# Predict: a wait ahead of TensorE's last jump, one ScalarE tile moved, three dummy products removed

## The chip, the cores and the metric

The kernel runs on one core of a Trainium2 chip. The metric is the device time of one execution in microseconds (us); lower is better. The core's engines run side by side and meet at semaphores: TensorE (PE; PEld are its weight loads), VectorE (DVE), ScalarE (ACT), GpSimd (POOL) and SyncE (SP), which issues most transfers. A name with a q (PEq, SPq) is the engine's sequencer.

## The reference

A transformer block with modulated layer norms, in float32. B = 2 batches, T = 512 tokens, C = 256 channels, 16 heads of 16, 704 hidden units.

```
mod = (silu(c) @ wmod).reshape(2, 6, 1, 256)
sa, ca, ga, sb, cb, gb = mod's six parts; ga, gb kept at least 0.25 from zero
h   = layernorm(x) * (1 + ca) + sa
q, k = elu(h Wq^T) + 1, elu(h Wk^T) + 1; v = h Wv^T
out = q (k^T v) / (q . sum k + 1e-6), per head
x   = x + ga * (out Wo^T)
h   = layernorm(x) * (1 + cb) + sb
x   = x + gb * down(silu(gate(h)) * up(h))
```

gate, up and down are integer weights, less 128 and times a scale for each row.

## The kernel before, in words

Each engine has one hand-written list of instructions, and semaphores order the lists against each other. A token tile is 128 tokens by 256 channels; there are 8, four to a batch. To keep float32 accuracy, each projection is a sum of three products of rounded parts: high by high, low by high, high by low.

**The start, TensorE's list (lines 1100 to 1120).** TensorE first runs dummy products, `warm_up(n)` at line 1090: n products of a tile of ones with itself, whose result nothing reads. Each is two rows of the trace. `WARM_UP` (line 45) holds the four counts, 5, 6, 1, 2. Five come at the very start. Then the row silu(c) is transposed (line 1104), six more follow, and TensorE waits for the modulation's operands: `cs_ready` and the transfer of wmod (line 1107). Then come the modulation's products (line 908), Wk's four transposes (`kv_weight(0)`, line 900), the transpose of the modulation (line 915), one dummy, Wv's four transposes (`kv_weight(1)`), two dummies whose last one marks the bank `warm` as filled, and `h_transposed(0, 0)` (line 930): eight transposes that turn the first batch's normalised tiles xn, two for each of tiles 0 to 3, in that order. Tiles 0 to 2 are VectorE's (`xn_tiles`, line 314, gives 3), tile 3 is ScalarE's. Wq's transposes follow, and then the first K and V projection (`kv_project_together`, line 948, first rows at line 953), which waits for both engines' halves of act_hi and for the high halves of Wk and Wv.

**The start, the other engines.** VectorE makes the statistics of batch 0, GpSimd the reciprocal root (line 407), VectorE neg_mean (line 628), three xn tiles (line 631), the modulation's copy (lines 674 and 675), and, from the turned xn, its half of act_hi (line 644) and then the low halves of Wk and Wv (line 663). ScalarE's list (line 544 on) copies the modulation rows (line 464), rounds Wk's high half out of the bank (`hi_of`, line 472), makes xn tile 3 (`normalise`, line 500, which waits for neg_mean), rounds Wv's high half, and makes its half of act_hi (line 508) and h_full (line 512). GpSimd makes the low half of act_hi from these (line 422), and later the feed-forward weights less 128 (line 414). All inputs are transferred by a list of SyncE (lines 356 to 377), in a fixed order.

**The end.** TensorE reads a counter on the chip (line 1179) and branches: `pe.If(wide < 1)` runs `ffn(False)`, the side taken here, and the `Else` side, which lies between it and the end of the program, runs `ffn(True)` with additional products. `ffn` ends with the last down projection (lines 1080 to 1088). For each finished tile VectorE scales the bank (line 803) and, in the second batch, adds the residual (line 806), which increments `y_ready[1]`; in the first batch GpSimd adds it and increments `y_ready[0]`. For every tile SyncE waits for the increment and issues the store (line 384), and at last waits for all stores. After its list each engine drains, and all meet in closing semaphores (shown under line 107).

Of the kernel before, what the change touches and what calls it, by code (L numbers as in the profile page):

```python
# [25 lines left out]
NT = T // P  # L26
# [15 lines left out]
EXACT = 2.0 ** 12  # L42
NUM = P + HPC
FFN_FILL = range(0, 2), range(2, 6), range(6, NPIECE)
WARM_UP = 5, 6, 1, 2
H_LOW_AT = 2
H1_AT = 2
BANKS = 8
# [53 lines left out]
def adaln_block(nc, x, Wq, Wk, Wv, Wo, wq_gate, s_gate, wq_up, s_up, wq_down, s_down, c, wmod, out):  # L102
# [4 lines left out]
    with ctx:  # L107
# [3 lines left out]
        def sem(name):  # L111
            return ctx.enter_context(nc.semaphore(name))
# [68 lines left out]
        def wkv_part(buf, w):  # L181

            return buf[:, :, w * C:(w + 1) * C]
# [34 lines left out]
        def ps(*name):  # L218
            return bank[place[name][0]]

        def wait_filled(eng, *name):
            i, nth = place[name]
            eng.wait_ge(filled[i], nth)

        def fills(ins, *name):
            ins.then_inc(filled[place[name][0]], 1)
# [65 lines left out]
        y_ready = [sem("y_ready_pool"), sem("y_ready_vector")]  # L292
# [21 lines left out]
        def xn_tiles(norm, b):  # L314

            return 3 if (norm, b) == (0, 0) else NT // 2
# [139 lines left out]
        def _(act):  # L456
# [4 lines left out]
            def mod_rows_out(part):  # L461

                act.wait_ge(mod_rows_filled, part + 1)
                act.activation(mod_rows[:, part, :], ps("mod", part)[:, 0:P], ACT.Copy).then_inc(mod_rows_copied, 1)

            def hi_of(ready, to, *use):

                wait_filled(act, *use)
                src = ps(*use)[:, :]
                if len(to.shape) == 3:  # L470
                    src = src.rearrange("p (a n) -> p a n", a=to.shape[1])
                return act.activation(to, src, ACT.Copy).then_inc(ready, 1)
# [23 lines left out]
            def normalise(norm, b):  # L496

                act.wait_ge(neg_mean_ready, norm * B + b + 1)
                for n in range(b * NT + xn_tiles(norm, b), (b + 1) * NT):
                    act.activation(xn[:, n, :], x_tok[:, n, :], ACT.Identity, bias=neg_mean[:, n:n + 1],  # L500
                                   scale=rstd[:, n:n + 1]).then_inc(xn_ready[1], 1)
# [40 lines left out]
                hi_of(ffn_hi_ready, ffn_T(ffn_hi, j), "ffnT", j)  # L542

            mod_rows_out(0)
            hi_of(w_hi_ready, wkv_part(wkv_hi, 0), "wkvT", 0)
            normalise(0, 0)
            hi_of(w_hi_ready, wkv_part(wkv_hi, 1), "wkvT", 1)
            h_out(0, 0)
            hi_of(w_hi_ready, wq_hi, "wqT", 0)
# [336 lines left out]
        def _(pe):  # L886
# [25 lines left out]
            def modulation_turned(part):  # L912

                pe.wait_ge(mod_rows_copied, part + 1)
                fills(pe.transpose(ps("mod", part)[:, P:2 * P], mod_rows[:, part, :], ident[:]), "mod", part)

            def h_transposed(norm, b, some=range(NT)):
                if 0 in some:
                    for k in range(KC):
                        wait_free(pe, "hT", norm, b, k)  # L920
                earlier = [divmod(i, B) for i in range(norm * B + b)]
                ours = xn_tiles(norm, b)
                for t in some:

                    if t < ours:
                        pe.wait_ge(xn_ready[0], sum(xn_tiles(*e) for e in earlier) + t + 1)
                    else:
                        pe.wait_ge(xn_ready[1], sum(NT - xn_tiles(*e) for e in earlier) + t - ours + 1)
                    for k in range(KC):
                        last = pe.transpose(ps("hT", norm, b, k)[:, t * P:(t + 1) * P],  # L930
                                            xn[:, b * NT + t, k * P:(k + 1) * P], ident[:])
                        if t == NT - 1:
                            fills(last, "hT", norm, b, k)
# [122 lines left out]
            def ffn(with_low):  # L1056
# [24 lines left out]
                for t, m in early + [(t, m) for t in range(NT) for m in range(MC) if (t, m) not in early]:  # L1081
# [5 lines left out]
                    if m == MC - 1:  # L1087
                        fills(last, "down", 1, t)

            def warm_up(products):  # L1090
                for _ in range(products):
                    last = pe.matmul(ps("warm", 0)[:, 0:P], ones[:], ones[:], start=True, stop=True)  # L1092
                return last

            def kv_weight(w):
                pe.wait_ge(w_in[1 + w], 16)
                fills(transposed(("wkvT", w), [w_nat[:, 1 + w, o, k * P:(k + 1) * P] for k in range(KC) for o in range(KC)]),
                      "wkvT", w)

            pe.wait_ge(ones_ready, 1)  # L1100
            warm_up(WARM_UP[0])
            pe.wait_ge(const_ready, 4)
            pe.wait_ge(cs_rows_ready, 1)
            pe.transpose(ps("mod", 0)[:, P:P + B * KC], cs_rows[:], ident[0:B * KC, 0:B * KC]).then_inc(cs_turned, 1)
            warm_up(WARM_UP[1])
            pe.wait_ge(cs_ready, 1)
            pe.wait_ge(wm_in[0], 16)
            modulation(0, range(SA, GA))
            kv_weight(0)
            modulation_turned(0)  # L1110
            warm_up(WARM_UP[2])
            kv_weight(1)
            fills(warm_up(WARM_UP[3]), "warm", 0)
            h_transposed(0, 0)
            pe.wait_ge(w_in[0], 16)
            fills(transposed(("wqT", 0), [w_nat[:, 0, o, k * P:(k + 1) * P] for k in range(KC) for o in range(KC)]), "wqT", 0)
# [93 lines left out]
```

## Time and profile before

| what | value |
|---|---|
| time, three runs | 90.82, 90.77, 88.14 us (median 90.77) |
| the profiled execution, its own time | 88.41 us |
| its span, first to last instruction | 86.6 us |
| TensorE busy | 80.7 us (93%) |
| VectorE busy | 65.0 us (75%) |
| ScalarE busy | 54.6 us (63%) |
| GpSimd busy | 23.8 us (28%) |
| granted TensorE clock, mean | 1.000 |

Times in the profile count from the start of the span. A busy engine is one that executes; waiting, jumping and issuing transfers are not counted. The time of an execution is longer than the span, by what happens ahead of the first and after the last instruction of the kernel.

### The profile page before, as it was taken

The numbers are of one execution on the slowest core, as the hardware profiler recorded it, in microseconds if no ns is written. First come the engines' busy times: TensorE is split into PE (matmuls) and PEld (weight loads), VectorE is DVE, ScalarE is ACT, GpSimd is POOL, SyncE is SP. The second block draws the span as 40 slices with busy tenths as digits, with TensorE's granted clock in tenths as the row PEclk, the third lists the DMA queues.
The fourth block names the chain that finished last, engine by engine and source line by source line (L and its number), as shares of the span: only waits on it lengthen the run. The fifth ranks groups of instructions, "written<-read, shape, count | busy, mean of one in ns | idle before, by whom it ended". The sixth has DMA issues, their size and how long they took to land. (4 is left out here: it accounts for less than half of the span.)

```text
span 86.6 us, 1583 instructions
## 1 busy us (share of the span) xinstructions
PE 80.7 (93%) x550; PEld 70.9 (82%) x550; DVE 65.0 (75%) x162; ACT 54.6 (63%) x109; POOL 23.8 (28%) x37
## 2 busy tenths in 40 slices
PE   4979799999999999999999999999999999999950
PEld 4868688878789899899998798888888988999940
DVE  2085499869797649699999697669998898648770
ACT  3305790998574889969498995596878670452000
POOL 5004060945999500000013061200700004230300
PEclk9999999999999999999999999999999999999999
DMA  1999999991000000000000000000000001201134
GB/s 29 305 346 403 413 360 306 320 248 8 0 0 4 0 4 8 0 0 0 0 0 0 8 0 0 0 0 0 0 4 0 8 0 42 80 18 43 61 126 132
DMA packets 6849, 7.08 MB, mean 82 GB/s; under 512 B 2356, under 2 KB 5816, under 8 KB 6840
## 3 DMA queue, kind: packets, MB, share of 16 engines
q1 hardware_dynamic: 6832, 6.96, 25.3%
q8 instruction: 6, 0.10, 0.5%
q14 instruction: 3, 0.02, 0.1%
q10 hardware_dynamic: 8, 0.00, 0.0%
HBM read 5.91 MB, written 1.05 MB: 80 GB/s over the span
## 5 line engine op out<-in xcount | busy, mean ns | idle before, releaser
L1044 PE MATMUL bank<-act_hi,ffn_hi 128*128 128x512 f32 x44 | 13.5, 395 | 0.0
L1044 PE MATMUL bank<-act_lo,ffn_hi 128*128 128x512 f32 x44 | 13.4, 393 | 0.0
L784 DVE SCALAR_TENSOR_TENSOR inc_ring<-bank,suT,exp_ring 128x512 f32<-128x512 f32 (+1 forms) x12 | 9.0, 750 | 4.3 <-ACT exp_ring L532 2.0
L532 ACT ACTIVATE exp_ring<-bank,sgT 128x512 f32<-128x512 f32 (+1 forms) x12 | 8.0, 680 | 5.2 <-PE bank L1044 5.2
L407 POOL TENSOR_TENSOR rstd<-var_eps,neg_half 128x4 f32<-128x4 f32 x4 | 4.1, 1017 | 24.6 <-DVE var_eps L621 24.6
L422 POOL TENSOR_TENSOR act_lo<-h_full,act_hi 128x512 fp32r<-128x512 f32 x4 | 6.0, 1493 | 16.0 <-ACT h_full L512 16.0
L1044 PEld LDWEIGHTS bank<-act_lo,ffn_hi 128*128 128x128 f32 x44 | 8.3, 188 | 1.8
L539 ACT ACTIVATE work<-inc_ring 128x512 fp32r<-128x512 f32 (+1 forms) x12 | 7.5, 628 | 3.2 <-DVE inc_ring L784 3.2
L482 ACT ACTIVATE exp_ring<-bank 128x256 f32<-128x256 f32 (+1 forms) x12 | 5.6, 463 | 5.6 <-PE bank L961 2.3
L1044 PEld LDWEIGHTS bank<-act_hi,ffn_hi 128*128 128x128 f32 x44 | 7.9, 189 | 1.4
L890 PE MATMUL bank<-work,act_hi 128*128 128x256 f32 (+1 forms) x40 | 7.8, 305 | 0.2 <-issue 0.2
L428 POOL TENSOR_TENSOR qT<-qT,x_tok 128x256 f32<-128x256 f32 x4 | 3.0, 739 | 15.0 <-DVE qT L803 15.0
L794 DVE TENSOR_TENSOR work<-inc_ring,work 128x512 fp32r<-128x512 f32 x10 | 7.1, 707 | 0.0
L1092 PE MATMUL bank<-ones 128*128 128x128 f32 x28 | 5.6, 361 | 1.1 <-DVE ones L599 1.1
L414 POOL TENSOR_SCALAR work<-w_int 128x512 fp32r<-128x512 int32 x9 | 6.5, 744 | 0.5 <-DMA w_int<-in_L_ffn_wq_up 0.5
L890 PEld LDWEIGHTS bank<-work,act_hi 128*128 128x128 f32 x40 | 5.9, 188 | 0.8 <-issue 0.4
L612 DVE BATCH_NORM_STATS2 stats<-x_tok 128x6 f32<-128x256 f32 x16 | 5.8, 415 | 0.4 <-DMA x_tok<-in_L_attn_x 0.3
L1074 PEld LDWEIGHTS bank<-ffn_hi,work 128*128 128x128 f32 x44 | 5.8, 191 | 0.3
L702 DVE SCALAR_TENSOR_TENSOR k_tok<-exp_ring,inc_ring 128x256 f32<-128x256 f32 x8 | 4.8, 615 | 1.6 <-ACT inc_ring L483 1.6
L1074 PE MATMUL bank<-ffn_hi,work 128*128 128x256 f32 x44 | 5.9, 283 | 0.0
L1092 PEld LDWEIGHTS bank<-ones 128*128 128x128 f32 x28 | 5.0, 266 | 1.1 <-DVE ones L599 1.1
L1085 PE MATMUL bank<-ffn_hi,work 128*128 128x256 f32 x44 | 5.6, 285 | 0.0
(100 smaller groups left out, 174.9 us busy)
## 6 DMA issues: line engine op xcount, KB each, us to landing
x_tok<-in_L_attn_x SPq DMA_DIRECT2D x2, 512.0 KB, 5.0
wm<-in_L_wmod SPq DMA_DIRECT2D x1, 1024.0 KB, 8.5
out<-qT SPq DMA_DIRECT2D x8, 128.0 KB, 1.9
w_int<-in_L_ffn_wq_down SPq DMA_DIRECT2D x1, 704.0 KB, 9.2
w_int<-in_L_ffn_wq_gate SPq DMA_DIRECT2D x1, 640.0 KB, 10.4
w_int<-in_L_ffn_wq_up SPq DMA_DIRECT2D x1, 640.0 KB, 9.6
wm<-in_L_wmod SPq DMA_DIRECT2D x1, 512.0 KB, 5.0
w_nat<-in_L_attn_Wk SPq DMA_DIRECT2D x1, 256.0 KB, 5.2
```

What stands on the lines that cost most here:

```text
L414: pool.tensor_scalar(nat_blocks(ffn_nat, j), nat_blocks(w_int, j), -float(ZERO_POINT), 1.0, ALU.add, ALU.mult).then_inc(ffn_nat_ready, 1)
L422: pool.tensor_tensor(act_lo[:, 0, b * T:(b + 1) * T], h_full[:, 0, :], act_hi[:, 0, b * T:(b + 1) * T].bitcast(F32), ALU.subtract).then_in ...
L482: act.activation(exp_ring[:, i % RING, 0:width], src, ACT.Exp).then_inc(exp_ready, 1)
L532: last = act.activation(silu_ring[r, i % RING, :], ps("gate", b, m)[r, :], ACT.Silu, scale=sgT[r, m:m + 1])
L539: act.activation(gu_hi[b][r, m, :], gu_ring[r, (b * MC + m) % RING, :], ACT.Copy).then_inc(gu_hi_ready, 1)
L612: dve.bn_stats(stats[:, n, :], x_tok[:, n, :]).then_inc(bn_done, 1)
L784: last = dve.scalar_tensor_tensor(gu_ring[r, i % RING, :], up, suT[r, m:m + 1], silu_ring[r, i % RING, :], ALU.mult, ALU.mult)
L794: dve.tensor_tensor(gu_lo[b][:, m, :], gu_ring[:, i % RING, :], gu_hi[b][:, m, :].bitcast(F32), ALU.subtract).then_inc(gu_lo_ready, 1)
L890: last = pe.matmul(dst, lhsT, rhs, start=i == 0, stop=i == len(pairs) - 1)
L1044: last = pe.matmul(ps(name, b, m)[:, :], up_weight(weight, names.index(name), k, m), act[:, k, tok], start=step is steps[0], stop=step is ...
L1074: last = pe.matmul(ps("down", 0, t)[:, 0:C], lhsT, rhs, start=(i, j) == (0, 0), stop=i == MC - 1 and j == with_low)
L1092: last = pe.matmul(ps("warm", 0)[:, 0:P], ones[:], ones[:], start=True, stop=True)
```

## The change

Three edits. The second group of dummy products goes from 6 to 5, and the fourth group (two products, behind Wv's transposes) is gone; the third (one product, ahead of Wv's transposes) now marks the bank `warm` as filled. ScalarE makes its xn tile ahead of Wk's high half instead of behind it. And at the end of `ffn`, on either side of the branch, TensorE's sequencer waits until VectorE has finished the last sum of the second batch, `y_ready[1] >= 4`, so that the jump out of the branch comes after it.

```diff
-WARM_UP = 5, 6, 1, 2
+WARM_UP = 5, 5, 1
...
             mod_rows_out(0)
+            normalise(0, 0)
             hi_of(w_hi_ready, wkv_part(wkv_hi, 0), "wkvT", 0)
-            normalise(0, 0)
             hi_of(w_hi_ready, wkv_part(wkv_hi, 1), "wkvT", 1)
             h_out(0, 0)
...
                     if m == MC - 1:
                         fills(last, "down", 1, t)
 
+                pe.wait_ge(y_ready[1], NT)
+
...
             kv_weight(0)
             modulation_turned(0)
-            warm_up(WARM_UP[2])
+            fills(warm_up(WARM_UP[2]), "warm", 0)
             kv_weight(1)
-            fills(warm_up(WARM_UP[3]), "warm", 0)
             h_transposed(0, 0)
```

## Rows read from the trace of the kernel before

**Rows 1.** The chain that ended last: start us, us, what.
```profile
77.88 5.48 PE bank L1085 x44
...
83.38 0.44 DVE qT L803
...
83.84 0.42 DVE qT L806
```

**Rows 2.** Line 384, the stores: count, duration ns min/median/max, first and last start us.
```profile
L384 SPq DMA_DIRECT2D out<-qT x8: 332/333/878, 72.4 to 84.3; - x8
...
DMA to landing us min/median/max: 1.8/1.9/2.9
```

**Rows 3.** Line 107, the kernel's end, same columns.
```profile
L107 PEldq DRAIN  x1: 68/68/68, 85.1 to 85.1; - x1
L107 SPq COMPARE_BRANCH  x1: 33/33/33, 86.2 to 86.2; - x1
L107 SPq DRAIN  x1: 7/7/7, 86.3 to 86.3; - x1
```

**Rows 4.** Line 1184, TensorE's branch, same columns.
```profile
L1184 PEldq COMPARE_BRANCH  x2: 92/2047/4002, 49.3 to 81.0; - x2
```

**Rows 5.** Stretches: us, engines' busy time, granted clock, DMA share, GB/s.
```profile
11.00:46.00 35.00, 35.00 (x259) 30.60 (x259) 29.63 (x80) 27.11 (x65) 14.19 (x17) 1.00 0.28 76
46.00:49.00 3.00, 2.58 (x24) 2.15 (x23) 2.14 (x9) 2.57 (x6) 0.23 (x1) 1.00 0.02 5
49.00:83.00 34.00, 34.00 (x205) 30.11 (x205) 27.32 (x54) 20.19 (x33) 6.91 (x7) 1.00 0.06 20
```

**Rows 6.** Timeline of TensorE, 1 to 11 us: start us, us, rows merged.
```profile
1.10 2.50 PE L1092 MATMUL bank<-ones 128*128 128x128 f32 x10 [1.10 <-DVE ones L599]
...
3.19 0.42 PE L1092 MATMUL bank<-ones 128*128 128x128 f32 x1
...
3.73 2.12 PE L1092 MATMUL bank<-ones 128*128 128x128 f32 x12
6.34 0.65 PE L908 MATMUL bank<-wm,cs_wide 128*32 128x128 f32 x16 [0.49 <-DMA wm<-in_L_wmod]
6.96 0.66 PE L900 MATMUL bank<-ident,w_nat 128*128 128x128 f32 x4
...
7.79 0.60 PE L900 MATMUL bank<-ident,w_nat 128*128 128x128 f32 x4
8.22 0.61 PE L1092 MATMUL bank<-ones 128*128 128x128 f32 x4
8.67 1.04 PE L930 MATMUL bank<-ident,xn 128*128 128x128 f32 x8
...
10.77 0.70 PE L953 MATMUL bank<-work,act_hi 128*128 128x512 f32 x2 [0.63 <-DVE act_hi L644]
```

**Rows 7.** Timeline of VectorE, 6 to 11 us.
```profile
7.41 0.16 DVE L628 SCALAR_TENSOR_TENSOR neg_mean<-mean_var,rstd 128x4 f32<-128x4 f32 x1 [1.15 <-POOL rstd L407]
7.48 1.05 DVE L631 TENSOR_SCALAR xn<-x_tok,mean_var,rstd 128x256 f32<-128x256 f32 x3
...
9.82 0.81 DVE L644 TENSOR_SCALAR act_hi<-bank,modT 128x512 fp32r<-128x512 f32 x1 [1.14 <-PE bank L930]
```

**Rows 8.** Timeline of ScalarE, 6 to 11 us.
```profile
7.65 0.60 ACT L472 ACTIVATE work<-bank 128x512 fp32r<-128x512 f32 x1 [0.33 <-PE bank L900]
8.15 0.59 ACT L500 ACTIVATE xn<-x_tok,neg_mean,rstd 128x256 f32<-128x256 f32 x1
8.64 0.59 ACT L472 ACTIVATE work<-bank 128x512 fp32r<-128x512 f32 x1
9.70 0.78 ACT L508 ACTIVATE act_hi<-bank,modT 128x512 fp32r<-128x512 f32 x1 [0.47 <-PE bank L930]
```

**Rows 9.** Timeline of GpSimd, 20 to 21 us.
```profile
20.41 1.73 POOL L422 TENSOR_TENSOR act_lo<-h_full,act_hi 128x512 fp32r<-128x512 f32 x1 [1.64 <-ACT h_full L512]
```

**Rows 10.** DMA queues: packets, MB, share of 16 engines.
```profile
q8 instruction: 6, 0.10, 0.5%
```

## The prediction

> **What bounds the kernel now.** I read the busy table first (TensorE at 93% of the span), then the chain that ended last, then the view of line 107, where all engines leave the kernel, and last the timelines of the first 11 us.
>
> The chain says that the end belongs to TensorE: 44 products of the last down projection, then one scaling and one sum of VectorE, which ends at 83.84 + 0.42 = 84.26 [rows 1]. The reader should see that this chain stops 2.3 us short of the span's 86.6. The remainder is the last store: issued at 84.3, landed 1.9 us later [rows 2], so that SyncE leaves its wait at 86.2, drains at 86.3, and the closing semaphores end the span 0.25 later [rows 3].
>
> TensorE has a part in this that the busy table can't show. Its sequencer takes the jump out of the true side of the `If` at 81.0, while 2.3 us of products still stand in the queue, and the jump lasts 4.0 us [rows 4]. It is over at 85.0, and TensorE's drain follows at 85.1 [rows 3]. SyncE is later than that by 1.2 us, so today the jump is free: it lies beside the last products, the last sum and the last store.
>
> Between 11 and 83 us TensorE is busy for all but 0.42 us, and that gap (46 to 49) lies ahead of the second norm's transposes, whose input VectorE makes from TensorE's own sums [rows 5]. So a start of the products that comes earlier travels to the end, as long as no transfer holds it.
>
> **The start: dummy products.** A dummy product is two rows of line 1092. Ten of them in the first batch start 0.23 apart (1.10 to 3.19), the four at 8.22 only 0.45 / 4 = 0.11 apart [rows 6]. The granted clock is shown as 1.00 in the long stretches [rows 5]; the rows' pace says that the first batch ran at the lower of the two levels (1.2 GHz) and those at 8.22 at the higher (2.4 GHz).
>
> One dummy leaves the second batch, 12 rows that start at 3.73 and end at 5.85. Next on TensorE are the modulation's products at 6.34, which waited 0.49 for wmod's transfer [rows 6]. Nothing comes earlier; the gap grows from 0.49 to about 0.7 (two rows at 0.11). Value: 0.
>
> The four rows at 8.22 go as well. They stand between Wv's transposes (7.79, four rows, last start 8.11) and the first turned xn at 8.67. Without them the transposes could start 0.45 earlier, at 8.22. They need their inputs: VectorE's three xn tiles run from 7.48 to 8.53 [rows 7], so tiles 0 and 1 are there by about 8.2, and tile 2 at 8.53. From an end on VectorE to TensorE's start it is 10.77 - (9.82 + 0.81) = 0.14 [rows 6, 7]. Tile 2's pair therefore starts at 8.53 + 0.14 = 8.67 instead of 8.67 + 4 x 0.11 = 9.11, and at the latest 0.07 after that. Tile 3 follows at about 8.92. Gain: 0.37 to 0.44. I take 0.37, since the pair of tile 1 may also start a little late. Bounds: 0.45 if nothing waits, 0 if ScalarE's tile is late; below 0 only through the clock (a rival).
>
> **The start: ScalarE's order.** ScalarE makes Wk's high half at 7.65, xn tile 3 at 8.15 (ends 8.74), and Wv's high half from 8.64 to 9.23 [rows 8]. Moved first, tile 3 waits for neg_mean, which VectorE ends at 7.57 [rows 7]; Wk's transposes, for which ScalarE waits today, end at 6.96 + 0.66 = 7.62 [rows 6]. So the new wait ends as early as the old one: tile 3 runs at about 7.65 and ends at 8.24. Queued behind it are Wk's high half (now 8.15 to 8.75), Wv's at 8.64 as before, and ScalarE's act_hi and h_full. Wk's high half is first needed by the products at 10.77, and these waited for VectorE's act_hi [rows 6, 7], so its 0.5 us are covered. If the cover went, the price would be those 0.5. What the swap buys is small: unswapped, tile 3 would be there at 8.74 + 0.14 = 8.88, just ahead of the 8.92 at which it is now wanted. It is insurance, value 0 to 0.05, and 0 in the sum.
>
> Then act_hi moves: VectorE's from 9.82 to 9.45 (it waited 1.14 for the transposes), ScalarE's from 9.70 to 9.33, which is after Wv's high half ends at 9.23 [rows 7, 8]. The first projection starts at 10.40 instead of 10.77. Further on, GpSimd waits for transfers of weights that don't move; but what TensorE needs of GpSimd next, act_lo at 20.41, waited 1.64 for ScalarE [rows 9], so the 0.37 is not lost there. I carry 0.37 to the end.
>
> **The end: the wait.** TensorE's sequencer now stands on the semaphore of VectorE's fourth sum until 84.26 - 0.37 = 83.89. Queued behind the wait are the jump, TensorE's drain and its part of the closing semaphores, and every engine waits for the last. No product stands behind it, so the queue of products is not held. From the end of a sum to a store's issue it is 84.3 - 84.26 = 0.04 [rows 1, 2]; I take the same for TensorE, so the jump starts at 83.93 instead of 81.0.
>
> How long does the jump last there? Two rows price it. Line 1184 has a compare and branch of 0.09 (the test that enters the true side) and one of 4.00 (the jump out of it) [rows 4]. The second is the very instruction that is moved; I take 4.00. A middle estimate: queue 8 moved six instruction packets of 0.10 MB / 6 = 16 KB each, 0.5% of 16 x 86.6 us, or 1.15 each [rows 10]; a store needs at least 1.8 from issue to landing [rows 2]; with half of that as its way there and back, one bare fetch is about 2.1. Ends kept: 0.09 and 4.0, with 2.1 between.
>
> By the Trainium skill (Runtime: NRT & Kernel Launch, section Instruction fetch mechanics) a taken branch to a target outside the instruction memory's window must fetch the target's page by DMA before execution goes on; the 4.00 of the jump beside the 0.09 of the test agrees, and the rule speaks against this change. The Trainium skill (Advanced Engine Details and Errata, section Control Flow Timing) prices a compare and branch at about 108 ns; the test's 92 ns agrees and the jump's 4002 ns doesn't. By that figure the jump would cost nothing and the time would be the first rival's 88.0.
>
> **The sum.** Jump from 83.93 to 87.93. Drain: 85.1 - 85.0 and its 0.07, about 0.15. Closing semaphores: from SyncE's drain at 86.3 to the span's end, 0.25. End at 88.3, against 86.6: +1.7. SyncE would be done at 86.2 - 0.37, two us sooner than that, so the last store is no longer what is late; the jump is. The profiled execution took 88.41, 1.8 more than its span; with the same 1.8 the forecast is 90.1. The run profiled lies near the lowest of the three (88.14), 2.4 below their median of 90.77; no row says what the others have more, so the sum stands against 88.41.
>
> **Rivals.**
> 1. The other side, not slower: the jump, begun after the queue has drained, is short enough to hide beside the last store. The point of decision is its length: SyncE's drain comes 86.3 - 84.3 = 2.0 after the wait ends, so up to about 1.9 the jump is covered. Then only the start counts: 88.41 - 0.37 = 88.0. For it: the 0.09 row, and the estimate of 2.1, close to cover; a fetch that began at 81.0 shared the transfer engines with the last stores, one of which took 0.88 to issue instead of 0.33 [rows 2]. Against it: the last two stores are just as near in the new place, and 4.00 is nearly twice a bare fetch, which no store's landing reaches (2.9 at most).
> 2. What follows the span needs TensorE too: the jump ends 2.9 later than today (87.9 against 85.0), and if the 1.8 around the span hang on TensorE's instructions rather than on the last semaphore, all of it counts: 88.41 + 2.9 = 91.3. For it: no row shows what fills the 1.8, and what TensorE runs past the jump comes by the same queue 8 [rows 10]. Against: today the jump ends 1.5 before the span's end, so the last semaphore is the nearer cause.
> 3. The clock: three dummies fewer, and TensorE is granted the lower level somewhere before 10.4. Price by the rows at either level: 0.23 - 0.11 = 0.12 for each of the 23 small rows from 6.96 on that stay (12 for Wk, Wv and Wq, 8 for xn, the turned modulation, one dummy of two), 2.8, less the 0.6 to 1.6 that TensorE waits there anyway or that isn't on the path (Wq's): 1.2 to 2. Time 91.3 to 92.1. Against: the second batch still has ten rows, and the gap grows by 0.2 alone.
>
> That the edit doesn't do what it says I give little: a wait on a constant that the last sum reaches can only hold the jump.
>
> **Chances.** Forecast 0.50 (own range 89.5 to 90.6: jump 3.5 to 4.3, gain 0.2 to 0.45); rival 1, 0.24; rival 2, 0.14; rival 3, 0.07; the rest 0.05. The likeliest time is 90.1. The range reaches from 87.9, to hold rival 1, to 91.6, to hold rival 2 and the lower half of rival 3. About 2% is what a measurement of this kernel can tell from no change: 86.6 and 90.2 here. The forecast lies on that upper edge, so it gives 0.26 to "same" and 0.24 to "slower"; rival 1 gives 0.22 to "same" and 0.02 to "faster"; rivals 2 and 3 give 0.21 to "slower"; the rest is shared. Together: faster 0.04, same 0.50, slower 0.46.
>
> **What would show it.** The first turned xn at 8.2 and the first projection at about 10.4. The jump's row at about 83.9, 4.0 long, TensorE's drain at 88, behind SyncE's. The forecast is wrong if the jump's row is under 2 us, if the span's end still follows SyncE's drain, or if TensorE's small rows are 0.2 apart after 6.3.

## The result, and the profile after

The changed kernel takes 89.97 us (median of ten executions, 89.48 to 90.54), the kernel before 89.15 (ten, 88.14 to 91.29). The ratio is 1.0151, with a 95% interval from 1.0106 to 1.0196: slower by 1.5%. It leaves out executions over 1.5% above the fastest of their kernel, which are four of the ten of the kernel before and none of the changed kernel's; over all ten the medians differ by 0.9%, and the means by 0.4 us, which the spread of the kernel before would hide. The profiled executions took 89.78 and 88.41, with spans of 88.0 and 86.6.

The jump first: line 1185 of the changed kernel (1184 before) with count, duration ns min/median/max, first and last start.

```profile
L1185 PEldq COMPARE_BRANCH  x2: 92/1947/3802, 48.8 to 83.8; - x2
```

It begins at 83.8, just behind the last sum (83.38 + 0.42 in the chain that ended last), and takes 3.80. It took 4.00 in [rows 4].

Then line 107, the kernel's end, same columns:

```profile
L107 SPq COMPARE_BRANCH  x1: 33/33/33, 87.4 to 87.4; - x1
L107 SPq DRAIN  x1: 7/7/7, 87.6 to 87.6; - x1
L107 PEldq DRAIN  x1: 68/68/68, 87.7 to 87.7; - x1
```

TensorE's drain, which was 1.2 ahead of SyncE's in [rows 3], is now the last. But the reader should see SyncE's row above it: SyncE leaves its wait for the stores at 87.4, only 0.3 ahead of TensorE, where the prediction had it two us earlier. The stores, line 384, say why:

```profile
L384 SPq DMA_DIRECT2D out<-qT x8: 332/332/360, 72.0 to 83.8; - x8
...
DMA to landing us min/median/max: 1.8/1.8/3.6
```

The last one, issued at 83.8 and landed at 87.4, needed 3.6 instead of the 1.9 of [rows 2]. So two things end late and nearly together: the jump, and the store beside it.

The trace's DMA packets say what holds the store. Stretches of the end: us, engines' busy time, granted clock, and, as the last two figures, DMA share and GB/s, where a packet counts in the stretch in which it starts:

```profile
83.80:85.25 1.45, 0.00 (x0) 0.00 (x0) 0.00 (x0) 0.00 (x0) 0.00 (x0) 1.00 0.38 119
85.25:86.20 0.95, 0.00 (x0) 0.00 (x0) 0.00 (x0) 0.00 (x0) 0.00 (x0) 1.00 0.00 0
86.20:87.00 0.80, 0.00 (x0) 0.00 (x0) 0.00 (x0) 0.00 (x0) 0.00 (x0) 1.00 0.06 10
```

One 16 KB packet of queue 8, which carries instructions, starts 0.97 after the jump, at 84.81, and takes 1.41, to 86.22. The store's packets stop at 85.17, and the last nine follow from 86.20, one behind the other. A store signals its landing in sixteen parts: fifteen signals come by 85.66, the sixteenth at 87.42. So one sixteenth of the store stands behind the instruction packet.

At the start, TensorE's timeline:

```profile
7.74 0.60 PE L900 MATMUL bank<-ident,w_nat 128*128 128x128 f32 x4
8.18 1.04 PE L930 MATMUL bank<-ident,xn 128*128 128x128 f32 x8
9.05 0.60 PE L900 MATMUL bank<-ident,w_nat 128*128 128x128 f32 x4
10.28 1.16 PE L953 MATMUL bank<-work,act_hi 128*128 128x512 f32 x4 [0.63 <-DVE act_hi L644]
```

The turned xn follow Wv's transposes without a gap, and the first projection comes at 10.28 instead of 10.77 [rows 6]. From Wv's transposes on, which leaves out when the transfers came, it is 10.28 - 7.74 = 2.54 against 2.98: 0.44 shorter. VectorE and ScalarE, from their timelines:

```profile
7.26 1.05 DVE L631 TENSOR_SCALAR xn<-x_tok,mean_var,rstd 128x256 f32<-128x256 f32 x3
```
```profile
7.38 0.60 ACT L500 ACTIVATE xn<-x_tok,neg_mean,rstd 128x256 f32<-128x256 f32 x1
```

VectorE's tiles ended at 8.31, 0.22 sooner than in [rows 7], so tile 2 was not waited for. On the clock the first projection starts 0.49 earlier, and 0.46 of this is left at the end: the last sum ends at 83.80 instead of 84.26 [rows 1].

### The profile page after: what moved, and what is told of

Its sections match the earlier page's. It is cut to its first block and busy times, and to the rows that moved or that the text cites. A ratio compares the mean times of both kernels' runs of the same rounds, so it can differ in the third digit from the quotient of the medians.

```text
span 88.0 us, 1571 instructions
## 1 busy us (share of the span) xinstructions
PE 80.5 (91%) x544; PEld 70.7 (80%) x544; DVE 65.0 (74%) x162; ACT 54.6 (62%) x109; POOL 23.6 (27%) x37
## 5 line engine op out<-in xcount | busy, mean ns | idle before, releaser
L1094 PE MATMUL bank<-ones 128*128 128x128 f32 x22 | 5.1, 406 | 1.1 <-DVE ones L599 1.1
L483 ACT ACTIVATE inc_ring<-bank 128x256 f32<-128x256 f32 (+1 forms) x12 | 5.6, 465 | 0.0
```

## The experiments

Two theories stood against each other for the end. A, that of the prediction: the price is the jump's own length. B: the price is that the jump's fetch meets the last store. For the start: the dummies bring the gain, or ScalarE's order does.

**The wait alone**, in the kernel before.

```diff
                         fills(last, "down", 1, t)
 
+                pe.wait_ge(y_ready[1], NT)
```

> The kernel before with the wait alone. If the jump's length is the price (theory A), the jump starts 0.04 after the last sum at 84.3, lasts 3.8 to 4.0, and the span ends 0.35 later, at 88.4 to 88.7: +1.8 to +2.1 over the 86.6 of before, time 90.2 to 90.5. If the wait costs only by what it does to the last store (theory B), the span also ends near 88, but behind SyncE's drain. If the earlier start is worth nothing at the end (rival), this run equals the changed kernel's 89.8; by A it is 0.4 to 0.5 above it.

Measured: 90.16, ratio 1.0112 (1.0051 to 1.0173), span 88.4. Lines 1186 (the jump), 384 and 107:

```profile
L1186 PEldq COMPARE_BRANCH  x2: 92/1697/3302, 49.5 to 84.7; - x2
```
```profile
DMA to landing us min/median/max: 1.8/1.8/3.1
```
```profile
L107 SPq DRAIN  x1: 7/7/7, 88.0 to 88.0; - x1
L107 PEldq DRAIN  x1: 8/8/8, 88.1 to 88.1; - x1
```

The wait alone makes the kernel slower, and again both ends are late. Against the changed kernel (another chip) it is 0.2 slower, not the 0.4 to 0.5 of theory A; that was measured again further down. The jump took 3.30 here, the last store 3.1.

**The start alone**, the changed kernel without the wait.

> The changed kernel without the wait: dummies and ScalarE's order alone. Theory A: the jump starts near 80.6 and is covered again; the first projection starts at 10.3 to 10.4, the last sum ends at 83.8 to 83.9, the last store lands 1.9 after its issue, span 86.1 to 86.2, time 87.9 to 88.0. If the 0.46 seen between the two profiles came from transfers that landed earlier in one execution, the span stays within 0.2 of 86.6.

Measured: 88.48, ratio 0.9906 (0.9868 to 0.9944). TensorE:

```profile
7.96 0.60 PE L900 MATMUL bank<-ident,w_nat 128*128 128x128 f32 x4
...
10.50 0.93 PE L953 MATMUL bank<-work,act_hi 128*128 128x512 f32 x3 [0.63 <-DVE act_hi L644]
```

10.50 - 7.96 = 2.54, as in the changed kernel. The gain is real, and this version beats both kernels.

The profiled execution, 89.37 and the second longest of the twelve, missed its expectation of the end: span 87.6, not 86.1 to 86.2. Line 384:

```profile
DMA to landing us min/median/max: 1.8/1.9/3.1
```

The last sum ended at 84.01, 0.1 later than expected, and the last store was issued at 84.03. But a second instruction packet follows the jump (80.78 to 84.30), from 85.03 to 86.03. The store's last nine packets start at 86.02, and one of its sixteen signals comes 1.3 behind the others, at 87.18. So a jump that TensorE's work covers can still delay the last store. In the profile of the kernel before, the second packet starts at 85.78, 0.13 after the store's last packet (85.65).

**The wait for the second sum**, two sums earlier.

```diff
-                pe.wait_ge(y_ready[1], NT)
+                pe.wait_ge(y_ready[1], 2)
```

> The changed kernel with TensorE waiting for the second sum of batch 1 instead of the fourth. The second sum ends near 81.85, so the jump runs from 81.9 to 85.7 and its drain ends near 85.8. Theory A: that is ahead of the last store, which lands 1.9 after 83.8 at 85.7; the span ends at 86.1 to 86.3, as without a wait, time 88.0. Theory B, by which a fetch beside the stores delays them: the store lands 0.5 to 1.8 later, span 86.7 to 88, with the jump over long before.

Measured: 88.77, ratio 0.9956 (0.9913 to 1.0), span 86.8. Lines 1185, 384 and 107:

```profile
L1185 PEldq COMPARE_BRANCH  x2: 92/2107/4122, 48.7 to 81.8; - x2
```
```profile
L384 SPq DMA_DIRECT2D out<-qT x8: 332/333/1105, 71.8 to 83.8; - x8
```
```profile
L107 PEldq DRAIN  x1: 68/68/68, 86.0 to 86.0; - x1
L107 SPq COMPARE_BRANCH  x1: 33/33/33, 86.4 to 86.4; - x1
L107 SPq DRAIN  x1: 7/7/7, 86.6 to 86.6; - x1
```

Most of the price is gone once the jump starts 2.0 earlier: TensorE's drain comes 0.6 ahead of SyncE's. By the first rival's reckoning the jump would then be covered up to 2.0 + 1.9 = 3.9; it lasted 4.12, and was covered because the store was late too. The store's issue began at 83.8 and its landing was waited for until 86.4, 2.6 instead of 1.9: the issue itself took 1.1 instead of 0.33, and ended at 84.88, behind the jump's instruction packet (82.94 to 84.50). So part of B holds too.

**No far target**: the wait kept, the Else side left out (the added products for wide weights).

```diff
             with pe.If(wide < 1):
                 ffn(False)
-            with pe.Else():
-                ffn(True)
```

> The changed kernel, wait kept, with the Else side left out (the additional products for wide weights, which these inputs don't take), so that TensorE has no far target to jump to. If the price is the fetch behind a far jump, the 3.8 go, the last store lands 1.8 to 1.9 after its issue, and the span is that of a covered jump: 86.0 to 86.2, time 87.8 to 88.0. If the price is the wait itself or TensorE's late drain, the span stays at 87.5 to 88.

Measured: 88.34, ratio 0.9895 (0.9806 to 0.9984), span 86.4. Lines 1185, 384 and the instruction queue:

```profile
L1185 PEldq COMPARE_BRANCH  x2: 87/132/178, 49.1 to 84.2; - x2
```
```profile
DMA to landing us min/median/max: 1.8/1.8/1.9
```
```profile
q8 instruction: 4, 0.07, 0.3%
```

The same wait, at the same place, costs nothing when the target is near: the branch at 84.2 takes 0.18, the store lands in 1.9, and queue 8 moves four packets, where the changed kernel's page has five. The far jump is the cause of both late ends. (This kernel leaves out the side for wide weights, so it can't stand in for the others.) The Trainium skill (Runtime: NRT & Kernel Launch, section Instruction fetch mechanics) says that a taken branch to a target outside the loaded window of pages forces a DMA fetch; this run and the changed kernel agree, 0.18 against 3.80.

**The jump after all stores have landed.**

```diff
-                pe.wait_ge(y_ready[1], NT)
+                pe.wait_ge(out_stored, 16 * NTILE)
```

> The changed kernel with TensorE's wait put behind the landing of all eight stores, so that the jump's fetch and the last store can't meet. Theory A (the jump is 3.3 to 4.0 long by itself): the last sum ends at 83.8 to 84.2, the last store lands 1.8 to 1.9 after its issue at about 85.8 to 86.1, the jump then takes 3.3 to 4.0, span 89.6 to 90.3, time 91.4 to 92.1. Theory B (the jump is short when no store is beside it, and the two only hold each other up): store as in A, but the jump takes about 2.1, span 88.3 to 88.6. If the store again needs 3.1 to 3.6, the fetch is not what holds it.

Measured: 91.22, ratio 1.0236 (1.0173 to 1.0299), span 89.3. Lines 1185 and 384:

```profile
L1185 PEldq COMPARE_BRANCH  x2: 92/1697/3302, 48.9 to 85.6; - x2
```
```profile
DMA to landing us min/median/max: 1.8/1.8/1.9
```

This parts the two. The jump by itself, with no store near, is 3.30 long: theory A, and not the 2.1 of the prediction's estimate. Its packet starts 0.97 after the jump and takes 0.92, and 1.42 more pass before the jump is over; the prediction had put 0.9 for the two ways together, where 2.4 were measured. The store by itself is 1.9. Together they needed 3.80 and 3.6 in the changed kernel, but 3.30 and 3.1 in the run with the wait alone. So the packet holds up the store; that the store also lengthens the jump is not shown.

**The dummies alone**, in the kernel before.

```diff
-WARM_UP = 5, 6, 1, 2
+WARM_UP = 5, 5, 1
...
-            warm_up(WARM_UP[2])
+            fills(warm_up(WARM_UP[2]), "warm", 0)
             kv_weight(1)
-            fills(warm_up(WARM_UP[3]), "warm", 0)
```

> The kernel before without the three dummy products, ScalarE's order as before. Worked from the prediction, ScalarE's tile 3 ends at 8.74 and is wanted at 8.92, so the gain is nearly that of both edits: the first turned xn follows Wv's transposes directly, the first projection starts 0.3 to 0.45 earlier, time 0.3 to 0.5 below the kernel before. If ScalarE's order is what brings the gain (rival), the last pair of turned xn waits about 0.3 to 0.5 for ScalarE's tile and the first projection stays within 0.15 of the kernel before.

**ScalarE's order alone**, in the kernel before.

```diff
+            normalise(0, 0)
             hi_of(w_hi_ready, wkv_part(wkv_hi, 0), "wkvT", 0)
-            normalise(0, 0)
```

> The kernel before with ScalarE's tile ahead of Wk's high half, all dummies kept. By the prediction nothing waits for that tile: the turned xn stand behind the dummies at 8.6 to 8.7 either way, the first projection starts as before, time within 0.2 of the kernel before. If the order matters, the first projection starts 0.2 to 0.5 earlier.

Measured: dummies 0.9962 (0.99 to 1.0023), order 1.0016 (0.9953 to 1.0079), medians 89.73 and 90.25 beside 89.41 of the kernel before. The times can't tell either from no change. The timelines can; the dummies alone, then the order alone:

```profile
7.61 0.60 PE L900 MATMUL bank<-ident,w_nat 128*128 128x128 f32 x4
8.04 1.08 PE L930 MATMUL bank<-ident,xn 128*128 128x128 f32 x8
...
10.20 1.17 PE L953 MATMUL bank<-work,act_hi 128*128 128x512 f32 x4 [0.63 <-DVE act_hi L644]
```
```profile
7.90 0.60 PE L900 MATMUL bank<-ident,w_nat 128*128 128x128 f32 x4
8.33 0.61 PE L1092 MATMUL bank<-ones 128*128 128x128 f32 x4
8.78 1.04 PE L930 MATMUL bank<-ident,xn 128*128 128x128 f32 x8
...
10.89 0.70 PE L953 MATMUL bank<-work,act_hi 128*128 128x512 f32 x2 [0.63 <-DVE act_hi L644]
```

From Wv's transposes to the first projection: 2.59 and 2.99, against 2.98 before and 2.54 with both. The dummies bring 0.39 here, the order nothing alone. It is 2.54 in all eight profiles with both edits and 2.98 to 2.99 in all four with every dummy kept. The 0.05 between 2.59 and 2.54 is not shown to be the order's: in the trace of the dummies alone, the one late weight load is the fifth, for VectorE's tile 2, at 8.47, just behind that tile's end at 8.42, while ScalarE's tile 3 ended at 8.56, ahead of its own first load at 8.64.

**The sides swapped**, no wait: the side that runs becomes the Else side, so the far jump moves to the test.

```diff
-            with pe.If(wide < 1):
-                ffn(False)
+            with pe.If(wide > 0):
+                ffn(True)
             with pe.Else():
-                ffn(True)
+                ffn(False)
```

> The changed kernel's start without the wait, and the two sides of the branch swapped: the side that runs here is the Else side, so the far jump is the test near 49 and the end is reached without a jump. Theory A: the test takes 3.3 to 4.0 instead of 0.09; 3.0 of products stand in TensorE's queue then, so TensorE stands still for 0.5 to 1.2 there, and at the end no fetch meets the last store, which lands in 1.8 to 1.9: span 86.6 to 87.4, time 88.4 to 89.2, narrowly spread. If the jump's price hangs on the end of the kernel alone, the test stays short and the time is about 87.9.

Measured: 90.42, ratio 1.011 (1.004 to 1.018), span 88.9. Line 1183 and the chain that ended last:

```profile
L1183 PEldq COMPARE_BRANCH  x1: 3702/3702/3702, 49.7 to 49.7; - x1
```
```profile
48.85 3.06 PE bank L890 x24
51.91 1.69 issue
```

The far jump costs 3.70 here too, of which TensorE stands still for 1.69; my 0.5 to 1.2 was too little, since the queue still held 51.9 - 49.7 = 2.2 of products and not 3.0. The last store landed in 1.9. Span and time missed their expectation; besides the jump, 0.6 of the span was lost ahead of the test (VectorE's xn, with which its chain begins, stands at 47.02, and at 46.42 in the start alone). The jump's price belongs to the far target, not to the end of the kernel; the kernel before paid nothing in its profile only because 4.0 lay beside the products, sums and stores that remained.

**The parts on one chip.** Three kernels once more.

> The changed kernel once more, on the same chip as the next two, since the wait alone (1.011) and the start alone (0.991) multiply to 1.002 and not to the 1.015 measured on another chip. If the parts add up: 0.4 to 0.5 below the wait alone and 1.6 to 2.1 above the start alone, 89.6 to 90.1. If the start is worth nothing once the jump is exposed (rival): within 0.15 of the wait alone.

> Dummies and ScalarE's order without the wait, once more: 87.9 to 88.6, 0.3 to 0.9 below the kernel before. If the earlier gain was the spread of the kernel before, the interval includes 1.

> The wait alone, once more: 90.0 to 90.5, with the jump again 3.3 to 4.1 long from the last sum and TensorE's drain behind SyncE's.

Measured: changed 90.03, ratio 1.014 (1.0077 to 1.0203); start alone 0.9908 (0.9822 to 0.9995), median 89.7; wait alone 90.54, 1.019 (1.0117 to 1.0263). The kernel before had a median of 90.03 on this chip too, between 88.23 and 91.32. The changed kernel is 0.51 below the wait alone, which the times by themselves don't show, as the intervals overlap. The traces do: from Wv's transposes to the last sum it is 75.96 to 76.35 in the seven profiles with both edits of the start (the swapped sides left out) and 76.48 to 76.97 in the four with every dummy kept. So the start's gain reaches the last sum, with the jump exposed or not.

The start alone missed its 87.9 to 88.6 by its median. Its ratio repeats, but rests on two executions of 88.03 and 88.04; the other four took 89.6 to 90.5, and in the profiled one (89.77) the last store landed 3.5 after its issue, behind a second instruction packet again. The product of the parts, 1.010, lies within the interval of the whole. In the trace of the wait alone the jump took 4.16 and the last store 3.9, in the changed kernel's 4.06 and 3.9:

```profile
L1185 PEldq COMPARE_BRANCH  x2: 92/2077/4062, 49.7 to 84.6; - x2
```
```profile
DMA to landing us min/median/max: 1.8/1.8/3.9
```

## Why the prediction was right or wrong

Wrong in what it made of its own sum. The sum said +1.7 on the profiled execution, 1.9%; 90.1 is close to the 89.97 measured. The step that failed is the one on how the sum stands to the median: it set 88.41 against a median of 90.77, said that no row explains the 2.4 between them, and went on. Read against that median, 90.1 is a gain; measured, the change is a loss of 1.5% in the ratio. By the prediction's own measure of 2% that is no change; the interval, 1.1 to 2.0%, shows a loss all the same.

What the runs showed in place of the step: without the wait, the last store lands 1.9 after its issue in the profiled execution of the kernel before, and 3.1 to 4.0 after it in longer ones. Four of the longer ones are kept as traces: the start alone twice, the dummies alone, and the order alone, in which TensorE's list is that of the kernel before (90.32, span 88.6, store 3.7). In each, the second instruction packet, behind the covered jump, holds one sixteenth of the store. The profiled execution of the kernel before escaped this by 0.13, and that it did was luck. So "today the jump is free" is shown for the execution that the sum stood on, and for no other. The wait puts the jump's first packet beside the last store every time (all four profiles with the wait for the fourth sum and the far jump). Against an execution like the one profiled this costs 1.4 of span, 88.0 for 86.6; the four longer ones have spans of 87.6 to 88.6 without any wait. No long execution of the kernel before itself is kept as a trace, so that its longer ones have the same cause is likely and not shown.

Step by step:
- The jump becomes the path, at its own length: right. It is late by the wait and by nothing else that the wait holds (the run without a far target). The size, 4.00, was near: 3.80 in the profile, 3.30 to 4.16 in the runs. The "bare fetch" of 2.1 was too short: 3.30.
- "SyncE would be done at 86.2 - 0.37": wrong. It was 87.4, because the jump's instruction packet holds one sixteenth of the last store. The sum didn't suffer, since TensorE's drain still came 0.1 behind SyncE's.
- The dummies' gain, 0.37: 0.44 on the rows, 0.46 at the end. Tile 2, taken as the limit, came 0.22 earlier and was none; it was one, by 0.05, with the dummies alone. This and the jump's 0.2 explain +1.4 instead of +1.7: 0.09 + 0.20 = 0.29.
- ScalarE's order, 0 to 0.05: right as far as shown (0.00 alone, at most 0.05 with the dummies).
- Rival 1: its premise, a jump of under 2, fell with 3.30. Its point of decision, 1.9, took the store as undisturbed; the wait for the second sum covered a jump 0.2 longer than it allows.
- Rival 2, all 2.9 of the jump's delay counted: fell; time less span is 1.8 after as before. Rival 3, the clock, fell: TensorE's small rows from 6.9 on are 0.11 apart as before. (Its sum slipped: 2.8 less 0.6 is 2.2 and not 2, so its time would reach 92.3.)

## What to carry to other kernels

A jump over a large side of a branch costs some microseconds, and the busy table doesn't show it: look at the sequencer's rows and at what they lie beside. Where products are still queued and stores still to come, such a jump can be covered; a wait ahead of it lays its whole length open. Its instruction packets, one within the jump and one behind it, can each delay a transfer beside them, so a covered jump is only free when both are clear of the last store; a near target costs 0.18 and moves no packet here. When one profiled execution lies far from the median of the runs, find the base before giving chances.

## What was not expected of the hardware

A bare far jump is 3.30 (no store near), not the 2.1 that one packet and a store's overhead add up to. Where it began together with the last store, the store landed late: 3.1 beside a jump of 3.30, 3.6 beside 3.80, 3.9 beside 4.06 and beside 4.16, against 1.9 with no jump. In these four traces, and in the four with a late store behind a covered jump, the picture is the same: fifteen of the store's sixteen signals come within 1.9 of its issue, one comes 1.2 to 2.2 later, and the store's last nine packets begin within 0.02 of the end of an instruction packet of 0.92 to 1.67. That this sixteenth shares one of the sixteen transfer engines with the packet is the plain reading; the records don't name the engine.

A part that comes 1.2 to 2.2 late would account for much of the 3 us over which the executions of the kernel before spread, but not for all of it: without the Else side, and so without a far jump, one execution of four took 90.64 beside 88.11 to 88.43, and it was not profiled.
